# A pipelined retention, attention and expert layer: one loop of twenty slots with its stages at shifted times

## The edit

The loop has twenty slots (K), and every stage that stood behind the slots is put into one of them. Attention scores of a batch begin at slot 8 (LAG) of its own pass, as soon as the maxima of its first four heads are known, and end in slot 3 of the next pass; the expert units begin at slot 9 (CS) of that next pass and end in slot 6 of the one after it. The maxima are turned, spilled and placed in four groups rather than at once. The score products read the operands of the maximum products; their copy (`aqx`, `akx`) is gone. Several tiles that shared memory get their own, and the residual is copied to `Y` ahead of the next one. Within a slot the up product is issued ahead of the retention scores, and VectorE reads it ahead of them. The bank order is planned anew, for the fuller and the emptier passes separately. Of the new `iteration` of TensorE and of VectorE the added lines are shown; a "..." stands for the lines before and for other functions.

```diff
-NEXT = 6
-U0 = UNITS - H
+K = 20
+LAG = 8
+CS = 9
...
-        moT = hid[:, 0, :]
-        tY, s_res = (hid[:, k, :].rearrange("p (i d) -> p i d", i=NT) for k in (1, 2))
+        moT = sb("moT", [P, S])
+        tY = moT[:].rearrange("p (i d) -> p i d", i=NT)
+        s_res = sb("s_res", [P, NT, D])
...
-        m_done = sig("neg_max_step", 3)
-        m_spilled, m_slotted = sig("neg_max_spilled", 16), sig("neg_max_slotted", 16 * HG)
-        x_copied = sig("slots_copied", 32)
-        pv_done = sig("pv_step_done", G * NT)
+        m_done = sig("neg_max_step", 3 * G)
+        m_spilled = sig("neg_max_spilled", 16 * G)
+        m_slotted = [sig(f"neg_max_slotted_group{g}", 16 * HG) for g in range(G)]
+        pv_done = sig("pv_step_done", H - 1)
...
+        def unit_at(s):
+
+            return s - CS if s >= CS else s + K - CS
...
+            def slot_maxima(b, g):
+
+                sp.wait_ge(*bank_read(f"mT{g}", b))
+                sp.dma_start(d_m[g], rows_T[0:2 * HG, :]).then_inc(m_spilled.sem, 16)
+                sp.wait_ge(*m_spilled.count(b, 16 * (g + 1)))
+                for m in range(HG):
+                    sp.dma_start(aqp[SLOT * m + ROWS:SLOT * m + MROWS, g, :].bitcast(F32),
+                                 d_m[g].rearrange("(a m) s -> m a s", m=HG)[m]).then_inc(m_slotted[g].sem, 16)
...
-                    ins_ = mm(pair(use)[:, k, :], akx[r, g, j * P:(j + 1) * P], aqx[r, g, :])
+                    ins_ = mm(pair(use)[:, k, :], akp[r, g, j * P:(j + 1) * P], aqp[r, g, :])
...
             def iteration(i, A, Bs, C, last=False):
                 b, c = i - 1, i - 2
...
                 ahead = A and not last
...
+                for s in range(K):
+                    early = s < NT
+                    scores = Bs if early else A and s >= LAG
+                    m, of = (s + H - NT, b) if early else (s - LAG, i)
+                    unit, units = unit_at(s), (b if s >= CS else c)
+                    has_unit = (Bs if s >= CS else C) and unit < UNITS
+                    has_down = (Bs if s >= CS else C) and 0 <= unit - 2 < UNITS
+                    if s == 0:
+                        if Bs:
+                            att_pv(i, b, 11, False)
+                    elif s <= NT:
+                        if Bs:
+                            att_pv(i, b, s + H - NT - 1, A)
+                    elif A and s > LAG:
+                        att_pv(i, i, s - LAG - 1, s <= H)
+                    if s % NT == 1 and (Bs if s == 1 else A or (Bs and s == 5)):
+                        sums_transposed(i, s // NT)
+                    if C and s == CS:
+                        pe.wait_ge(*bank_read("moe", c))
+                        four("mo", c, lambda k: moT[:, k * P:(k + 1) * P])
+                    if s == LAG and A and Bs:
+                        pe.wait_ge(*bank_read("h2T", i))
+                    if scores:
+                        att_scores(i, of, m, 0)
+                    if A and s < H:
+                        if s == 0:
+                            pe.wait_ge(*bank_read(f"st{NT - 2}", i - 1))
+                        if s == 7:
+                            pe.wait_ge(*bank_read("av", i))
+                        if Bs and s == 9:
+                            pe.wait_ge(*bank_read("lg", i))
+                        if Bs and s == 12:
+                            pe.wait_ge(*bank_read("wT", i))
+                        max_scores(i, s, 1)
+                    if has_unit:
+                        gate(units, unit)
+                    if Bs and s == 5:
+                        context_transposed(i)
+                    if Bs and s == 6:
+                        residual(i)
+                    if A and s == 16:
+                        maxima(i, 3)
+                    if ahead and s == 16:
+                        transposes(i + 1)
+                    if ahead and s == 17:
+                        project(i + 1, "rk", w_rk, xnT)
+                    if ahead and s == 18:
+                        project(i + 1, "rq", w_rq, xnT)
+                    if ahead and s == 19:
+                        values_gates(i + 1, (0, 1))
+                    if A and 0 < s <= H:
+                        ret_sums(i, s - 1, (Bs if s <= NT else s > 2 * NT))
+                    if has_down:
+                        down(units, unit - 2)
+                    if scores:
+                        att_scores(i, of, m, 1)
+                    if A and s < H:
+                        max_scores(i, s, 0)
+                    if ahead and s == 17:
+                        project(i + 1, "rks", w_rks, xnT)
+                    if ahead and s == 18:
+                        project(i + 1, "rqs", w_rqs, xnT)
+                    if ahead and s == 19:
+                        values_gates(i + 1, (2, 3))
+                    if has_unit:
+                        up(units, unit)
+                    if A and s < H:
+                        ret_scores(i, s)
+                    if A and s in (4, 8, 12):
+                        maxima(i, s // NT - 1)
+                    if Bs and s == 4:
+                        gated_transposed(i)
+                    if Bs and s == 5:
+                        retention_out(i)
+                    if A and s == 6:
+                        attention_v(i)
+                    if Bs and s == 7:
+                        h2_transposed(i)
+                    if Bs and s == 8:
+                        router(i, A)
+                    if Bs and s == 11:
+                        combine(i, A)
+                    if ahead and s == 16:
+                        project(i + 1, "aq", w_aq, hT)
+                        project(i + 1, "ak", w_ak, hT)
+                    if ahead and s == 18:
+                        keys_transposed(i + 1)
+                    if ahead and s == 19:
+                        states(i + 1)
 
...
+            def keep_residual(c):
+
+                v.wait_ge(*stored.before(c))
+                v.tensor_copy(Y[:], X1[:]).then_inc(kept.sem, 1)
...
             def iteration(i, A, Bs, C, last=False):
                 b, c = i - 1, i - 2
...
+                ahead = A and not last
+                for s in range(K):
+                    unit, units = unit_at(s), (b if s >= CS else c)
+                    has_unit = (Bs if s >= CS else C) and unit < UNITS
+                    if Bs and s == 1:
+                        context(i, b, 2)
+                    if Bs and s == 5:
+                        context(i, b, 3)
+                    if A and s == 13:
+                        context(i, i, 0)
+                    if A and s == 17:
+                        context(i, i, 1)
+                    if C and s == CS:
+                        final(c)
+                    if A and s % NT == 0 and s:
+                        maxima(i, s // NT - 1)
+                    if C and s == 5:
+                        keep_residual(c)
+                    if Bs and s == 6:
+                        retention_out(i)
+                    if Bs and s == 8:
+                        split_h2(i)
+                    if C and s == 10:
+                        gated(c)
+                    if ahead and s == 17:
+                        low_parts(i + 1)
+                    if A and s < H:
+                        row_max(i, s, 1)
+                    if has_unit:
+                        gate(units, unit)
+                    if Bs and s == 6:
+                        residual(i, C)
+                    if ahead and s == 17:
+                        rotary_term(i + 1, 2)
+                    if ahead and s == 18:
+                        rotary_term(i + 1, 0)
+                    if ahead and s == 19:
+                        keys_copy(i + 1)
+                        values_gates(i + 1, (0, 1))
+                    if A and s < H:
+                        row_max(i, s, 0)
+                    if ahead and s == 17:
+                        rotary_term(i + 1, 3)
+                    if ahead and s == 18:
+                        rotary_term(i + 1, 1)
+                    if ahead and s == 19:
+                        values_gates(i + 1, (2, 3))
+                    if has_unit:
+                        up(units, unit)
+                    if A and s < H:
+                        ret_mask(i, s)
+                    if A and s == 1:
                         gate_silu(i)
...
+                    if A and s % NT == 2 and s > NT:
+                        group_variances(i, s // NT - 1)
+                    if ahead and s == 7:
                         norm_stats(i + 1)
...
+                    if Bs and s == 7:
+                        norm2(i)
+                    if Bs and s == 8:
+                        router_shift(i)
+                    if Bs and s == 9:
+                        router_top(b)
+                    if Bs and s == 10:
+                        router_weights(b)
+                    if ahead and s == 19:
+                        states(i + 1)
```

(167 more changed lines are left out.)

711 lines of the change are left out of this document (281 added, 430 removed).

## What the kernel has to compute

```python
xn = _layernorm(x)
# retention branch
qk = jnp.einsum('bhsd,bhtd->bhst', qr, kr) * mask
denom = jnp.clip(jnp.abs(jax.lax.stop_gradient(qk).sum(-1, keepdims=True)), 1.0, None)
qk = qk / denom
out = jnp.einsum('bhst,bhtd->bhsd', qk, vr).transpose(0, 2, 1, 3)
...
out = jax.nn.silu(g) * out
s = out @ Wo + bo
# attention and experts
h = rmsnorm(X, norm1_w)
scores = jnp.einsum('bshd,bthd->bhst', q, k) * scale
attn = jax.nn.softmax(scores, axis=-1)
ctx = jnp.einsum('bhst,bthd->bshd', attn, v).reshape(B, S, d)
X = X + ctx @ wo
h2 = rmsnorm(X, norm2_w).reshape(B * S, d)
logits = h2 @ router_w
probs = jax.nn.softmax(logits, axis=-1)
topw, topi = jax.lax.top_k(probs, TOP_K)
...
eout = jnp.einsum('etf,efd->etd', jax.nn.silu(gate) * up, e_down)
spec = jnp.einsum('etd,te->td', eout, combine)
...
x = x + s * _silu(X + shared + spec)
```

## Where the time went without the edit

| | before |
|---|---|
| median of three runs | 2521.57 us (2505.85 to 2526.05) |
| profiled execution | 2522.12 us, span 2520.4 us |
| TensorE (PE) busy | 2191.4 us (87%), 14064 products |
| VectorE (DVE) busy | 1632.7 us (65%) |
| ScalarE (ACT) busy | 992.5 us (39%) |
| GpSimd (POOL) busy | 769.0 us (31%) |
| chain that ended last | PE 58%, issue 22%, DVE 10%, POOL 5%, ACT 2% |

### Its profile

How to read it: one execution, slowest core, us unless ns; L and a number is a source line. 1 busy time by engine, 2 the same in 40 slices (tenths; PEclk the granted TensorE clock), 3 DMA queues, 4 the chain that set the end, 5 groups by cost and what they waited for, 6 DMA issues and landing times.

```text
span 2520.4 us, 42140 instructions
## 1 busy us (share of the span) xinstructions
PE 2191.4 (87%) x14064; PEld 1180.5 (47%) x14064; DVE 1632.7 (65%) x2811; ACT 992.5 (39%) x1573; POOL 769.0 (31%) x756
## 2 busy tenths in 40 slices
PE   3879898998979899897979989797998979898976
PEld 2544454454545454454545445454544545454432
DVE  5645576666767676676767667576776757676233
ACT  1024344353434444343434434344443434443531
POOL 0212233241423324142422414242251424233212
PEclk8565799999999999999999989899998999998989
DMA  6020303113040311304030130403013040401110
GB/s 194 1 65 1 116 19 99 47 57 85 22 125 22 100 42 59 84 22 125 22 112 30 61 85 18 125 22 112 30 61 85 18 125 22 121 21 57 36 36 29
DMA packets 94325, 158.21 MB, mean 63 GB/s; under 512 B 9248, under 2 KB 38688, under 8 KB 90016
## 3 DMA queue, kind: packets, MB, share of 16 engines
q1 hardware_dynamic: 75680, 121.79, 16.4%
q10 hardware_dynamic: 18432, 33.56, 4.4%
HBM read 82.71 MB, written 39.06 MB: 48 GB/s over the span
## 4 chain that ended last, share of the span: by engine, by line
PE 58%; issue 22%; DVE 10%; POOL 5%; ACT 2%; DMA 1%; DVEq 1%; POOLq 0%; SPq 0%; ACTq 0%
PE psum L434 56%; POOL hid L1362 2%; POOL gn L1336 1%; DVE mx L882 1%; PE psum L440 1%; PE psum L575 1%; DVE rsc L843 1%; ACT arena L1152 1%; DVE rot L800 1%; POOL rs L1353 1%; POOL rot L1328 1%; DVE hid L977 1%; DVE arena L922 0%; DVEq L790 0%; DVE hid L983 0%
## 5 line engine op out<-in xcount | busy, mean ns | idle before, releaser
L1152 ACT ACTIVATE arena<-psum 128x1024 f32<-128x1024 f32 x512 | 525.2, 1026 | 891.2 <-PE psum L434 891.2
L882 DVE TENSOR_REDUCE mx<-psum 128x2 f32<-128x1024 f32 x512 | 625.4, 1222 | 274.0 <-PE psum L434 273.1
L1362 POOL TENSOR_TENSOR hid<-hid,wbc 128x512 f32<-128x512 f32 x256 | 340.1, 1328 | 1366.3 <-DVE hid L983 1366.3
L434 PE MATMUL psum<-hid,w_down 128*128 128x512 f32 x576 | 315.9, 635 | 1.3 <-POOL hid L1362 1.3
L434 PEld LDWEIGHTS psum<-qd,krm 32*128 32x128 f32 x2048 | 290.9, 202 | 12.8
L434 PE MATMUL psum<-qd,krm 32*128 32x128 f32 x2048 | 295.0, 287 | 0.0
L977 DVE SCALAR_TENSOR_TENSOR hid<-hid,psum 128x512 f32<-128x512 f32 x288 | 197.2, 685 | 149.7 <-ACT hid L1213 149.7
L434 PE MATMUL psum<-aqx,akx 26*128 26x512 f32 x1024 | 264.1, 512 | 31.5 <-issue 11.8
L434 PEld LDWEIGHTS psum<-aqx,akx 26*128 26x128 f32 x1024 | 97.5, 187 | 404.7 <-issue 355.5
L434 PE MATMUL psum<-arena,vt 128*26 128x512 f32 x2048 | 284.7, 629 | 2.1 <-ACT Os L1160 1.8
L434 PE MATMUL psum<-akp,aqp 24*128 24x512 f32 x1024 | 273.3, 529 | 12.1 <-DVE mx L882 10.9
(11 more groups left out here) (177 smaller groups left out, 2715.1 us busy)
## 6 DMA issues: line engine op xcount, KB each, us to landing
wbc<-d_w ACTq DMA_DIRECT2D x128, 256.0 KB, 3.3
aqx<-aqp SPq DMA_DIRECT2D x16, 1024.0 KB, 4.5
akx<-akp SPq DMA_DIRECT2D x16, 1024.0 KB, 8.6
aqp<-d_aq SPq DMA_DIRECT2D x64, 192.0 KB
akp<-d_ak SPq DMA_DIRECT2D x64, 192.0 KB
d_aq<-aq_hi SPq DMA_DIRECT2D x32, 256.0 KB, 3.0
d_ak<-ak_hi SPq DMA_DIRECT2D x32, 256.0 KB, 3.7
x_in<-in_x SPq DMA_DIRECT2D x16, 256.0 KB, 8.8
```

Source lines behind the costliest of these rows:

```text
L434: return pe.matmul(o, l, r, start=start, stop=stop, **kw)
L882: v.tensor_reduce(mx[:, i, h:h + 2], pair(use), AX_X, ALU.max).then_inc(*read(use))
L1152: a.activation(PT[:, k:k + 2, :], pair(use), ACT.Exp).then_inc(*read(use))
L1362: p.tensor_tensor(t, t, wbc[:, e % WB, :], ALU.mult).then_inc(hidw.sem, 1)
```

## A guess before measuring

TensorE was taken to bound the steady slots; hidden idle against transposes, unpaired scores and new waits gave +3 us per batch, +42 us over 14 passes, less some 14 us of drain: 2550 us, range 2445 to 2615.

## Measured

Slower: a run takes 15.5% more time than it did.

The changed kernel takes 2899.91 us (median of four runs, 2897.34 to 2915.76) against 2513.71 us before: the ratio is 1.1545, with a 95% interval of 1.1472 to 1.1619. The forecast was 2550 us, with a range of 2445 to 2615 us.

What follows compares the result with a forecast made beforehand.

Steps and rivals of the forecast that it cites:

- 6 us of old waits hidden: Behind the steady slots, some 14 us of TensorE idle per batch; without the 8.06 us edge gap, about 6 us can be hidden.
- 2 us for more transposes: On TensorE, three more transposes of maxima per batch cost some 2 us by the transposes' own length.
- 6 us for new waits: New waits in slot 8 for h2, slots 9 and 10 on VectorE, slots 17 to 19 for projections: 6 us per batch.
- That TensorE bounds the steady slots, and that the products stay,: TensorE is busy 101.7 of 103 us of slots; the products stay, so the change can only remove idle time.
- the 77% of a slot: In slots 9 and 10, router, final sums and gating lie between VectorE's maxima, which were said to fill 77% already.
- The loop edge: TensorE's one gap at the loop's back edge, 8.06 us per batch, was kept unchanged in the new loop.
- The counter-case: Edge gap shrinks with fewer surrounding transfers and chains hide in fuller slots: 5 us per batch back, 2440 us; faster 0.36.
- Scores without their partner: In eight of twenty slots score products run without the maximum products they were paired with, costing 1 to 3 us per batch.
- The shorter drain: After the loop, the drain of 180 us (TensorE busy 136) gets shorter by some 14 us net of a longer fill.

## Afterwards

### Why the prediction was wrong

The main cause of the 386 us: moving the stages into the slots opened six waits of TensorE per pass, of 1.4 to 5.6 us and some 18 us together, because the short operations that they hang on now stand in in-order queues behind slot work; and the clock that TensorE is granted fell to 1.2 GHz behind them. Issuing those operations earlier, with all products in place, brought 2899.9 us down to 2630.5. Of the 29.1 us that a pass grew, 9.1 are idle time. The other 19.9 are busy time: some 9 are work that the array really has more of (8.9 us were left when the waits were out, the last one was filled and the clock was back at 0.97), and the other 11 are products at half clock.

The prediction had 3 us per pass: 6 us of old waits hidden, against 2 us for more transposes, 1 to 3 us for scores without a partner and 6 us for new waits. By these terms it is 3 to 5 us, of which it took the least.

**That TensorE bounds the steady slots, and that the products stay,** was right as far as it went. But the sum added only lengths of waits to it, as if busy time were fixed. It rose by 19.9 us per pass. The trace of the kernel before had the hint: the clock was 1.00 in the slots and 0.89 in the stretch behind them, where TensorE waited. The failed step is that the half clock behind a wait had no term in the sum. With products that nothing reads put into three of the waits, the waits ended where they had or 0.5 us sooner, the kernel's own work per pass took 144.9 instead of 151.1 us, and the kernel took 2808.8 instead of 2899.9 us in the better of two executions. The Trainium skill, "Perfetto Trace Analysis", section "Matmul Optimizations", says that "The matmul engine dynamically scales power based on utilization, so it's important that matmuls execute back-to-back in batches"; this trace agrees, with 1.13 us for a down product ahead of the waits in slots 7 and 8 and 2.08 us behind them.

**The 6 us for new waits** were mis-sized. Apart from the loop edge, TensorE now idles 21.0 us per pass; before it was 9.3, of which I expected 6 to be hidden. Most places were named rightly: slot 8 (1.78 us, behind 4.29 us for the norm in slot 7), slot 10 behind the router (2.87 us), and slots 17 and 19 (1.79 and 5.60 us); slot 13 was not. One reading was off: the 77% of a slot that VectorE was said to spend on maxima is all its work there; the two maxima of 1.22 us are 40% of 6.15 us. And GpSimd has no place in the prediction. The largest wait, 5.60 us in slot 19, was a sum of 1.26 us that stood behind a power of 2.91 us and three more operations in GpSimd's queue; with that sum alone moved ahead the kernel took 2818.6 us, 81 us less. The norm of the residual (4.29 us in slot 7) stood behind another such power, and ScalarE had a copy of the value product ahead of its own part, for which it waited on TensorE. GpSimd was busy only 31% of the span before; a share says nothing of where in the queue an operation stands.

**The loop edge** was to stay at 8.06 us. That figure was one pass; over the eleven passes the average before was 6.4 us, and it is 3.8 us after. The counter-case that I had named, a shrinking edge, came about, but it gives back only 2.6 us per pass; whether fewer transfers are the reason was not tested.

**Scores without their partner** cost 1 to 3 us in the forecast, and 3.4 us by an estimate from the trace. In the changed kernel two maximum products alone (at 1245.80 us) hold the next product off for 0.43 us, just as long as the four together (0.44 us at 1239.44):

```profile
1239.44 0.50 PE L512 MATMUL psum<-aqp,akp 26*128 26x512 f32 x2
1239.45 0.50 PE L512 MATMUL psum<-akp,aqp 24*128 24x512 f32 x2
1239.88 0.50 PE L512 MATMUL psum<-h_hi,w_gate_hi 128*128 128x512 f32 x1
...
1245.80 0.50 PE L512 MATMUL psum<-akp,aqp 24*128 24x512 f32 x2
1246.23 0.50 PE L512 MATMUL psum<-h_hi,w_gate_hi 128*128 128x512 f32 x1
```

A pass had 32 such pairs. Now it has 24 pairs, 8 halves of maximum products alone (slots 4 to 7) and 8 halves of scores alone (slots 16 to 19): 40 groups instead of 32, and 8 x 0.43 = 3.4 us per pass.

**Up products ahead of the retention scores** had no term at all. A full slot went from 6.15 to 6.36 us, 3.4 us in sixteen slots. With the old order put back alone the kernel took 2894.3 us, no gain that can be told, since the clock fell from 0.88 to 0.86; put back on top of the operations issued earlier it brought 55 us (2630.5 to 2575.5). With the more numerous transposes (three of maxima at 0.44 us, one of head sums at 0.58 us, about 1.9 us) the added work is estimated at 3.4 + 3.4 + 1.9 = 8.7 us per pass. With the operations issued earlier and the last wait filled, the array was busy 8.9 us longer than before, which agrees with this sum.

**The shorter drain** was to give 14 us net. Outside the eleven passes the time grew from 905 to 963 us, and the two further full passes in the loop there (27.5 and 30.7 us longer) take all of that: fill and drain together gave nothing.

What stays open: on top of the operations issued earlier, the old order and the filled last wait were not run together. Each alone gave 55 and 69 us; if they add up, 2630.5 less both is some 2506 us by this estimate, level with the kernel before. That they add up is not shown: the old order put back alone gave nothing, because the clock fell elsewhere.

### What to carry to other kernels

Before stages are spread into the slots of a loop, follow each chain through every engine's queue and ask what stands ahead of each short operation there, GpSimd's powers included; a chain that goes through several queues can wait in each. Price a wait of TensorE not by its length alone but by the products behind it at half clock, read from the clock column of the stretches that already wait. Where a wait cannot be moved, a few products that nothing reads can cost less than the clock that falls behind it. And read the clock again after each step: here the gain of one (the old order) was lost at half clock behind a wait that it left as long as it was.

### What the runs showed of the hardware

Adding products made the kernel faster twice: eleven per pass took 2899.9 to 2808.8 us (2873.6 in a second execution), and three per pass took 2630.5 to 2561.2 us. GpSimd needs 2.91 us for a power over 128x16 values, more than for a sum of 128x512 (1.26 us). Two narrow products on half of the array's rows keep the next full product off as long as four on all rows (0.43 and 0.44 us). The clock does not fall alike in every pass: in slot 13 of the changed kernel, where the wait is 1.4 to 1.8 us, it fell behind the wait for some 10 us in three of eleven passes, so that passes of one run lie between 173.9 and 181.3 us. With only the order of up products and retention scores put back, it fell there in all eleven.
